# Eight V units ahead of the pair steps, eight inside the first one, and the late modulation products behind the rows of maxima

**Profile.** The page is one execution under the profiler, slowest core; times in us unless marked ns, Lnnn a source line. Parts: engine busy times, 40 slices in busy tenths (PEclk is TensorE's granted clock), DMA queues, the critical chain, the costliest instruction groups (busy, mean ns, idle before and its releaser), DMA issues.

```text
span 480.1 us, 7794 instructions; the slowest of 8 cores (476.6 to 480.1 us)
## 1 busy us (share of the span) xinstructions
PE 459.0 (96%) x2810; PEld 280.0 (58%) x2810; DVE 346.4 (72%) x530; ACT 226.6 (47%) x447; POOL 330.1 (69%) x271
## 2 busy tenths in 40 slices
PE   8799998999999999999999999999999999899997
PEld 7656544544545445445455455455544676789997
DVE  3767788687888789778878878978757532869532
ACT  1444544544465544645445456345553424179740
POOL 2343368579889989989998998988999918014200
PEclk9999999999999999999999999999999899899999
DMA  6700110001200020120120011011004602000001
GB/s 179 243 1 1 60 52 0 1 1 46 56 2 33 16 54 0 46 56 2 45 52 5 0 47 46 0 46 46 3 0 110 201 0 84 5 1 2 22 23 45
DMA packets 13622, 19.64 MB, mean 41 GB/s; under 512 B 5768, under 2 KB 9360, under 8 KB 13328
## 3 DMA queue, kind: packets, MB, share of 16 engines
q1 hardware_dynamic: 13280, 19.08, 13.3%
q10 hardware_dynamic: 304, 0.07, 0.1%
HBM read 13.70 MB, written 1.11 MB: 31 GB/s over the span
## 4 chain that ended last, share of the span: by engine, by line
PE 75%; DVE 12%; DMA 4%; ACT 4%; issue 3%; SPq 1%; POOL 0%; DVEq 0%; ACTq 0%
PE O L788 19%; PE T L743 15%; PE M L555 8%; PE T L756 5%; PE M L603 5%; DVE mxp L1217 5%; PE R L509 4%; PE T L630 4%; PE M L630 3%; PE T L538 3%; DMA mrows<-top 2%; PE R L630 2%; DMA wd<-in_w_down 2%; PE R L603 1%; PE T L570 1%
## 5 line engine op out<-in xcount | busy, mean ns | idle before, releaser
L1093 POOL TENSOR_TENSOR acc<-acc,Pt 128x512 f32<-128x512 f32 x192 | 248.3, 1314 | 25.7 <-ACT Pt L948 14.5
L948 ACT ACTIVATE Pt<-T 128x512 f32<-128x512 f32 x256 | 135.8, 605 | 153.5 <-PE T L756 153.4
L1217 DVE TENSOR_REDUCE mxp<-M 128x2 f32<-128x1024 f32 x120 | 147.0, 1225 | 54.5 <-PE M L555 51.2
L788 PE MATMUL O<-Pt,Vp 128*64 128x512 f32 x512 | 125.6, 608 | 0.0
L788 PEld LDWEIGHTS O<-Pt,Vp 128*64 128x64 f32 x512 | 30.9, 137 | 61.0 <-issue 39.8
L555 PE MATMUL M<-k_high,q_high 64*128 64x512 f32 x250 | 58.7, 452 | 6.1 <-DVE mxp L1217 5.5
L555 PEld LDWEIGHTS M<-k_high,q_high 64*128 64x128 f32 x250 | 24.3, 183 | 63.4 <-DVE mxp L1217 32.8
L1093 POOL TENSOR_TENSOR acc<-Pt 128x512 f32<-128x512 f32 x32 | 41.7, 1324 | 16.4 <-ACT Pt L948 16.4
L743 PE MATMUL T<-q_high,k_high 64*128 64x512 f32 x256 | 51.8, 400 | 0.6 <-ACT Pt L948 0.6
L743 PE MATMUL T<-q_high,k_low 64*128 64x512 f32 x256 | 50.6, 391 | 0.0
L743 PE MATMUL T<-q_low,k_high 64*128 64x512 f32 x256 | 50.4, 389 | 0.0
(11 more groups left out here) (202 smaller groups left out, 696.5 us busy)
## 6 DMA issues: line engine op xcount, KB each, us to landing
Vp<-VS SPq DMA_DIRECT2D x8, 512.0 KB, 3.0
rb<-inverse_sums SPq DMA_DIRECT2D x14, 256.0 KB, 4.1
w_sb<-in_w SPq DMA_DIRECT2D x8, 256.0 KB, 6.8
xt<-in_x SPq DMA_DIRECT2D x2, 512.0 KB, 8.3
wp<-in_w_pair SPq DMA_DIRECT2D x8, 128.0 KB, 4.2
cos_sin<-in_rope SPq DMA_DIRECT2D x1, 1024.0 KB, 9.2
VS<-in_w_mod SPq DMA_DIRECT2D x1, 1024.0 KB, 13.1
wo<-in_w_out SPq DMA_DIRECT2D x1, 1024.0 KB, 6.1
```

Source lines behind the costliest of these rows:

```text
L788: mm = pe.matmul(OB[DH * h:DH * h + DH, :], Vp[u][:, k, DH * h:DH * h + DH], Pt[:, (2 * i + h) % P_RING, :], start=(k == 0), stop=(k == NT ...
L948: act.activation(Pt[:, j % P_RING, :], bank[:, :], ACT.Exp, scale=SCALE).then_inc(t_used, 1)
L1093: added = pool.tensor_tensor(sl, Pt[:, (j - 2 + h) % P_RING, :] if k == 1 else sl, Pt[:, (j + h) % P_RING, :], ALU.add)
L1217: dve.tensor_reduce(mxp[:, part, at:NT:TPH, m % 2], MM[:, :, :], AX.X, ALU.max).then_inc(m_used, 2)
```

**Old kernel.**

| | before |
|---|---|
| time, median of 3 | 480.87 us |
| the profiled execution's own time / span | 481.92 / 480.1 us |
| spans of the eight cores | 476.6 to 480.1 us |
| granted TensorE clock, mean per core | 0.989 to 0.993 |
| TensorE matmul (PE) busy | 459.0 us, 96% |
| VectorE (DVE) busy | 346.4 us, 72% |
| ScalarE (ACT) busy | 226.6 us, 47% |
| GpSimd (POOL) busy | 330.1 us, 69% |

**Task.**

```python
mod = (silu(c) @ wmod).reshape(8, 6, 1, 256)          # sa, ca, ga, sb, cb, gb
ga, gb = sign(g) * maximum(abs(g), 0.25)              # of each
h = layernorm(x) * (1 + ca) + sa                      # x: 8 x 1024 x 256
# attention, 16 heads of 64, inner layernorm with scale and bias, eps 1e-5
hn = layernorm(h) * ln_scale + ln_bias
q = rope(hn @ w_down_q.T @ w_up_q.T); k = rope(hn @ w_down_kv.T @ w_up_k.T)
v = hn @ w_down_kv.T @ w_up_v.T
attn = softmax(q @ k.T / 8) @ v                       # the top_k indices are dropped
x = x + ga * (attn @ w_out.T + h)
h = layernorm(x) * (1 + cb) + sb
# FFN 256 -> 1024 -> 256 with terms from tokens 1..16 of the sequence
x = x + gb * (gelu(h @ (W1 + s*m1).T + b1) @ (W2 + s*m2).T + b2)
```

**Modification.** Eight V units, those of the first half, stay ahead of the pair steps, one behind each of the eight maxima. The eight of the second half go into the first step, at slots 6, 10, 14, 18, 21, 22, 26 and 30. The late modulation weights are loaded into VS[4:7], which the second half of V writes, and the modulation products with their copies stand behind the transpose of the maxima. Nothing is computed otherwise.

```diff
@@ -48,7 +48,7 @@
 
 
 V_UNITS = [(t, f) for f in range(2) for t in range(NT)]
-V_EARLY, V_LATE, V_RATE = 0, 12, 100
+V_EARLY, V_LATE, V_RATE = 0, 8, 100
 V_ROWS = V_EARLY + MAXIMA // 2 * V_RATE // 100
 
 
@@ -82,13 +82,14 @@
 
 OWN, B = maxima_items("max2", MAXIMA // 2, (0, 1, 4, 6.5, 7, 9, 10.5, 11)), \
     maxima_items("max1", 0, (16, 18.5, 19, 21, 22.5, 23, 25, 27, 29, 31))
-FIRST = OWN[0] + OWN[1] + product(2, NEXT + 2) + OWN[2] + dve_item("rotated", NEXT + 2) + \
-    OWN[3] + dve_item("low", NEXT + 2) + OWN[4] + product(7, NEXT + 0) + OWN[5] + \
-    dve_item("rotated", NEXT + 0) + OWN[6] + dve_item("low", NEXT + 0) + OWN[7] + ROWS2 + product(14, NEXT + 1) + \
-    dve_item("rotated", NEXT + 1) + dve_item("low", NEXT + 1) + B[0] + [(17, "v", V_LATE), (18, "v", V_LATE + 1)] + product(18, NEXT + 3) + \
-    B[1] + dve_item("rotated", NEXT + 3) + B[2] + dve_item("low", NEXT + 3) + B[3] + [(21, "v", V_LATE + 2), (22, "v", V_LATE + 3)] + \
-    product(22, AFTER + 2) + B[4] + dve_item("rotated", AFTER + 2) + B[5] + dve_item("low", AFTER + 2) + B[6] + B[7] + \
-    B[8] + ROWS1 + product(30, AFTER + 0) + B[9]
+V_IN_FIRST = [[(slot, "v", V_LATE + n)] for n, slot in enumerate((6, 10, 14, 18, 21, 22, 26, 30))]
+FIRST = OWN[0] + OWN[1] + product(2, NEXT + 2) + OWN[2] + dve_item("rotated", NEXT + 2) + V_IN_FIRST[0] + \
+    OWN[3] + dve_item("low", NEXT + 2) + OWN[4] + product(7, NEXT + 0) + OWN[5] + V_IN_FIRST[1] + \
+    dve_item("rotated", NEXT + 0) + OWN[6] + dve_item("low", NEXT + 0) + OWN[7] + ROWS2 + V_IN_FIRST[2] + \
+    product(14, NEXT + 1) + dve_item("rotated", NEXT + 1) + dve_item("low", NEXT + 1) + B[0] + V_IN_FIRST[3] + \
+    product(18, NEXT + 3) + B[1] + dve_item("rotated", NEXT + 3) + B[2] + dve_item("low", NEXT + 3) + V_IN_FIRST[4] + \
+    B[3] + V_IN_FIRST[5] + product(22, AFTER + 2) + B[4] + dve_item("rotated", AFTER + 2) + B[5] + \
+    dve_item("low", AFTER + 2) + B[6] + V_IN_FIRST[6] + B[7] + B[8] + ROWS1 + V_IN_FIRST[7] + product(30, AFTER + 0) + B[9]
 
 A = maxima_items("max2", EARLY, (1, 3, 5, 7, 9, 10.5))
 LAST = A[0] + A[1] + A[2] + SUM + A[3] + A[4] + A[5] + [(12, "rows2", 1)] + dve_item("invert") + dve_item("guard") + \
@@ -198,8 +199,8 @@
     units = []
     for half in range(NHALF):
         units += [("turn_h", k, half) for k in range(KD)]
-    units += [(what, 0, 3) for what in ("proj", "swap")] + [("mod", 0, 1), ("mod", 0, 2)]
-    units += [("v", t, f) for t, f in V_UNITS[:V_ROWS]] + [("rows", 0, 0)] + [("v", t, f) for t, f in V_UNITS[V_ROWS:V_LATE]]
+    units += [(what, 0, 3) for what in ("proj", "swap")]
+    units += [("v", t, f) for t, f in V_UNITS[:V_ROWS]] + [("rows", 0, 0)] + [("mod", 0, 1), ("mod", 0, 2)]
     for p in range(NP):
         for i in range(2 * NT):
             units += [("score", p, 2 * i + h) for h in range(2)]
@@ -320,7 +321,7 @@
         sums, h3_l = shared([("sums", [P, HALF], f32)], [("h3_l", [P, 2, KD, QT], f32r)])
         h3_h, Vp0 = shared([("h3_h", [P, 2, KD, QT], f32r)], [("Vp0", [P, NT, P], f32)])
         Vp = [Vp0, Vp1]
-        wm = VS[:, 0:3, :].rearrange("p a s -> p (a s)").rearrange("p (k n) -> p k n", k=KD)
+        wm = VS[:, 4:7, :].rearrange("p a s -> p (a s)").rearrange("p (k n) -> p k n", k=KD)
 
         MM = ctx.enter_context(nc.psum_tensor("M", [P, 2, HALF], f32))
         RB = ctx.enter_context(nc.psum_tensor("R", [P, HALF], f32))
@@ -681,6 +682,14 @@
                 down(kind, 1)
             for n in range(1, 4):
                 first_proj(n)
+            pe.wait_ge(wv_split, 2)
+            for n in range(V_EARLY):
+                v_of(*V_UNITS[n])
+            for n in range(MAXIMA // 2):
+                maxima(0, n)
+                for unit in V_UNITS[V_EARLY:V_LATE][n * V_RATE // 100:(n + 1) * V_RATE // 100]:
+                    v_of(*unit)
+            max_rows(0, 0)
             pe.wait_ge(wm_rest_in, 16)
             bank = t_bank("mod", 0, 1)
             for j in range(2 * KD):
@@ -691,16 +700,6 @@
             bank = t_bank("mod", 0, 2)
             mod_row(bank, slice(0, D), 2 * D)
             mod_row(bank, slice(D, 2 * D), 5 * D).then_inc(t_ready, 1)
-            pe.wait_ge(wv_split, 2)
-            for n in range(V_EARLY):
-                v_of(*V_UNITS[n])
-            for n in range(MAXIMA // 2):
-                maxima(0, n)
-                for unit in V_UNITS[V_EARLY:V_LATE][n * V_RATE // 100:(n + 1) * V_RATE // 100]:
-                    v_of(*unit)
-            max_rows(0, 0)
-            for unit in V_UNITS[V_EARLY:V_LATE][MAXIMA // 2 * V_RATE // 100:]:
-                v_of(*unit)
 
             def step(p):
                 u = p % 2
@@ -925,17 +924,16 @@
             act.activation(rot[:, 1, HALF:S], filled("proj", 0, 3)[:, :], ACT.Copy).then_inc(t_used, 1)
             act.activation(swapped[:, 1, HALF:S], filled("swap", 0, 3)[:, :], ACT.Copy).then_inc(t_used, 1)
             first_high(1)
+            for n in range(V_LATE):
+                if n == FIRST_V:
+                    first_high(2)
+                take_v(*V_UNITS[n])
+            take_rows(0, 0)
             bank = filled("mod", 0, 1)
             act.activation(mod_t[:, 0:KD], bank[:, 0:KD], ACT.Copy)
             act.activation(mod_t[:, KD:2 * KD], bank[:, KD:2 * KD], ACT.Identity, bias=ones[:, 0:1]).then_inc(t_used, 1)
             act.activation(mod_rows[:, 2:4, :], filled("mod", 0, 2)[:, :].rearrange("p (n d) -> p n d", d=D), ACT.Copy)\
                 .then_inc(t_used, 1)
-            for n in range(V_LATE):
-                if n == FIRST_V:
-                    first_high(2)
-                take_v(*V_UNITS[n])
-                if n == V_ROWS - 1:
-                    take_rows(0, 0)
 
             for p in range(NP):
                 for j in range(4 * NT):
```

**Predicted.** TensorE was taken to bound the kernel, except VectorE at the first maxima and early first step. The step's 2.0 us and the start made 2.3 us, taken as 2.1 for partly filled waits: 483.0 us, range 481.0 to 484.6.

**Effect.** Run time went up by 2.2%.

The changed kernel took 492.16 us (median of 4, 490.72 to 494.61), against 481.49 us before: ratio 1.0223, 95% interval 1.0185 to 1.0261. It is slower by 10.7 us, on the side that the prediction gave a chance of 0.38, and far outside its range.

What follows compares the result with a forecast made beforehand.

Steps and rivals of the forecast that it cites:

- The step that failed: Ahead of the first step: VectorE makes q_low until 45.59 us, so the maxima can't start when the 3.67 us of products leave.
- The gain ahead of the step: First maxima, paced by VectorE's reductions: their rows come 0.6 us earlier, not 3.7.
- The exchange behind the rows: Behind the rows of maxima: four V units go, 2.96 us with the transpose, and 3.67 us of modulation products come in.
- the start of the step: First step: starts about 0.9 - 0.6, some 0.3 us, later.
- The V units inside the step: First step: TensorE gets four units more, 2.8 us, of which 2.0 us was to be the cost.
- Units at slots 6 and 10: First step, where TensorE waits about 0.4 us for VectorE's maxima: should cost some 0.3 us each.
- the unit at slot 14: First step, ahead of a rotary product whose chain ends in TensorE's wait of 0.62 us: costs all of 0.7 us.
- the unit taken away ahead of slot 18's product: First step: removing the unit ahead of the product of slot 18 gives 0.7 us back.
- those at 21 and 22: First step: the units at these slots keep theirs, so no cost was added for them.
- those at 26 and 30: First step, where TensorE is busy 8.00 of 8.00 us: the two units cost 1.4 us together.

**Why the prediction was wrong.**

**The main cause was not in the sum.** The late modulation products filled TensorE while ScalarE and VectorE prepared the first maxima. Taking them away leaves TensorE idle for 2.04 us, and behind that the granted clock goes from 1.00 to 0.50, that is from 2.4 to 1.2 GHz, on five of eight cores ahead of the rows of maxima, for some 7 to 27 us. With that idle time nearly filled by eight products of ones (0.25 us left), and nothing else changed, the kernel took 1.0098 of the time before in place of 1.0223, and no core's clock fell ahead of the rows. With the products moved alone, and all V units in their old places, it took 1.0196. So of the 10.7 us some 6 are this idle stretch, by the difference of the two ratios. The step that failed is this: the prediction said that the maxima could not start at once, and drew from it only that the gain was small, 0.6 us. It put the idle time that the moved products leave on TensorE at nothing, without a reason.

The Trainium skill ("TensorE: Matmul & The Clock Gate", section on the HAM clock gate) says that TensorE's clock has two levels, and that the gate sets it by how busy the engine has been recently. The runs here agree: in the profiled executions the granted clock is 1.00 or 0.50, and with the idle stretch of 2.04 us it fell ahead of the rows of maxima on thirteen of sixteen cores, with it filled on none of sixteen.

**The gain ahead of the step was sized well.** The rows of maxima were to come 0.6 us earlier, paced by VectorE's reductions. At full clock the piece from the last rotary product to the rows went from 15.36 to 14.61 us, 0.75 us. At half clock TensorE paces the rounds instead, and the piece grew to as much as 20.7 us. One round took 2.30 us in place of 1.34, first in the kernel before, then on core 2 of the changed one:

```profile
49.67 0.49 PE L555 MATMUL R<-k_high,q_high 64*128 64x512 f32 x1
...
51.01 0.49 PE L555 MATMUL M<-k_high,q_high 64*128 64x512 f32 x1
```

```profile
50.02 0.79 PE L556 MATMUL R<-k_high,q_high 64*128 64x512 f32 x1
...
52.32 0.79 PE L556 MATMUL M<-k_high,q_high 64*128 64x512 f32 x1
```

**The exchange behind the rows was near in size at full clock, and cost clock as well.** 3.67 us of products in place of four V units of 0.69 us was to add 0.9 us; it added 0.75, as the piece from the rows to the first score was 3.80 us against 3.05. With the 0.75 us gained, the start of the step comes out even, not 0.3 us later. But sixteen of these products have one column, and with these groups in place of four V units back to back the clock fell on five of eight cores between 57 and 61 us, even with the first gap nearly filled. That costs about 1 us in the mean of the cores. With the modulation products back ahead of the maxima and 24 products of 128 columns behind the rows, no core's clock fell. Which of the two groups of modulation products matters was not tried.

**The V units inside the step were mis-sized.** The prediction had 2.0 us for the step; it took 3.4 us more on every core at full clock (59.7 against 56.3). Units at slots 6 and 10 were to fill waits of TensorE of about 0.4 us for VectorE's maxima. Around slot 6 two such waits stood in the kernel before, and the unit fills the first, smaller one:

```profile
67.66 0.49 PE L555 MATMUL M<-k_high,q_high 64*128 64x512 f32 x2 [0.22 <-DVE mxp L1217]
...
69.57 0.49 PE L555 MATMUL M<-k_high,q_high 64*128 64x512 f32 x2 [0.41 <-DVE mxp L1217]
```

The price of one unit was read from four that stand in a row, 0.69 us each. A unit alone between other products costs more. This is the one at slot 6 in TensorE's timeline of the changed kernel (core 2, at full clock again):

```profile
75.71 0.40 PE L755 MATMUL T<-mrows,spread 64*128 64x512 f32 x2
76.03 0.50 PE L539 MATMUL T<-wv_h,c_h 128*128 128x512 f32 x1
76.37 0.39 PE L539 MATMUL T<-wv_l,c_h 128*128 128x512 f32 x1
76.60 0.40 PE L539 MATMUL T<-wv_h,c_l 128*128 128x512 f32 x1
76.93 1.08 PE L787 MATMUL O<-Pt,Vp 128*64 128x512 f32 x4
77.94 0.49 PE L556 MATMUL M<-k_high,q_high 64*128 64x512 f32 x2
...
79.85 0.49 PE L556 MATMUL M<-k_high,q_high 64*128 64x512 f32 x2 [0.41 <-DVE mxp L1215]
```

From 76.03 to 76.93 it takes 0.90 us: at the change of kind the starts are 0.34 and 0.33 us apart, not 0.23. Of the two waits it fills the first (0.22 us before, none at 77.94 now), and the second is as it was. Read from the same matmuls on core 3 after and core 1 before, slots 6 and 10 cost 0.66 and 0.42 us, where 0.3 each was expected; the unit at slot 14, ahead of a rotary product, cost 1.10 in place of 0.7; the unit taken away ahead of slot 18's product gave back 0.77; those at 21 and 22, now with maxima between them, cost 0.41 and not nothing; those at 26 and 30, where TensorE has no idle time, 0.87 each in place of 0.7. That is 3.56 us up to slot 30's product, of which 0.1 is given back behind it. With the V units alone moved and TensorE kept at work behind the rows, the step was 59.7 us on all eight cores too.

**The sum, put together.** At full clock the new order costs 3.4 us where 2.1 to 2.3 were expected. The idle stretch ahead of the maxima adds some 6 us to the slowest core by its clock, and the thin work behind the rows about 1 us. The slowest core decides, and the fall differs from core to core, from 2.9 to 10.5 us, so the time of the kernel is nearer to the worst core's loss than to the mean of 5.1.

**What to carry to other kernels.**

Work that looks free to move may be what keeps TensorE's clock: ahead of moving it, look what TensorE does in its place. Price an idle stretch of 2 us as a risk of half clock behind it: here it cost 3 to 27 us at half clock on thirteen of sixteen cores in one place, and 3 us on three of eight in another. A chip of eight cores takes the worst draw of eight. And price a unit of work at the place where it goes: alone between products of other kinds it took 0.87 to 0.90 us, in a row of its like 0.69.

**What the runs showed of the hardware.**

- All counts of cores are from one profiled execution of each kernel.
- 2.04 us of idle time, the same on all cores within 0.03 us, brought the clock down ahead of the rows of maxima on thirteen of sixteen cores (five in the changed kernel, all eight with the products moved alone), and on none of 32 in the four kernels that had work there. When it falls and how long it stays down differ from core to core: from 44 us to 71 us on one, from 46 us to 53 us on another.
- The length of the idle time does not settle it alone: 1.99 to 2.05 us in another place, with the first scores ahead of it and the rest of the first step behind, was followed by a fall on three of eight cores, of about 3 us each.
- With sixteen products of one column and eight of 256 behind the rows, 3.8 us in which TensorE is busy by the records, the clock fell on five of eight cores in each of the two kernels whose gap was filled; with products of 128 columns back to back there, on none of eight.
- A product of 128 columns of ones in plain float32 is two matmul records and takes 0.23 us; 17 took 3.96 us.
- What sets the moment and the length of a fall on one core was not tried; a gap of about 1 us was not tried either, as the run meant for it filled the gap almost whole.
